# Identity products that nobody reads, put ahead of TensorE's waits in a four-layer hybrid network

### What is the reference?

```python
# x: (4, 16, 16, 192) float32; 12 heads of 16 channels
# layer 0: windowed attention (14 x 14, relative positions), then MLP 192 -> 768 -> 192
x = shortcut + window_attention(ln(x, norm1_g, norm1_b))
x = x + gelu(ln(x, norm2_g, norm2_b) @ mlp_w1 + mlp_b1) @ mlp_w2 + mlp_b2
# layer 1: rfft2, complex block MLP on the modes (relu, softshrink), irfft2
x = irfft2(block_mlp(rfft2(x))) + x
t = to_tokens(x)
# layer 2: causal attention in blocks of 64 tokens with rms norm and rotary, quantised MLP
t = t + L2_attn(ln(t)); t = t + L2_ffn(ln(t))
# layer 3: full attention, then 8 experts of 192 -> 384 -> 192, the top 2 per token
t = t + L3_attn(ln(t)); t = t + L3_ffn(ln(t))
```

### What does the change do?

A helper `keep_busy` issues products of the 128 x 128 identity (as weights) with the identity repeated four times (512 columns) into a PSUM bank that is free there; nothing reads what they write. It is called ahead of TensorE's waits for other engines in both passes: before each layer norm transpose, before evictions are awaited, before the last turn back of each attention, and between some units. Each pass issues 166 such products; the first layer norm's transposes issue 15 more in the first pass alone, 347 in all. Three waits are moved or added with it: the wait for `qr_ev` now stands ahead of the wait for `b_low`, ahead of the second block's queries there are waits for `sq2`, `ra2` and single steps of `qk2_ev`, and ahead of the fifth layer norm's transposes there is one for `f1_ev`. In the expert stage nothing is changed.

```diff
+            def keep_busy(products, bank):
+
+                for _ in range(products):
+                    mm(ps[:, bank, :], ident_r[:], ident_r[:].unsqueeze(1).to_broadcast([128, 4, 128]),
+                       start=True, stop=True)
+
-            def ln_transposes(it, L, tiles, src):
+            def ln_transposes(it, L, tiles, src, idle, bank):
 
                 for t in range(tiles):
+                    keep_busy(idle[t], bank)
                     pe.wait_ge(*L.at(it, t + 1))
...
                     w, tiles, _ = groups[g]
+                    if g == len(groups) - 1:
+                        keep_busy(2, 7)
                     pe.wait_ge(*A["oe"].at(it, g + 1))
...
-                for last in ln_transposes(it, ln1["yn"], TILES, yn1):
+                for last in ln_transposes(it, ln1["yn"], TILES, yn1, (0, 3, 3, 3, 6) if it == 0 else (0,) * TILES, 7):
                     last.then_inc(ln1["tr"].sem, 1)
+                keep_busy(7, 7)
                 pe.wait_ge(*ln1["yT"].at(it, 4))
...
+                pe.wait_ge(*qr_ev.at(it, 2 * TILES))
+                keep_busy(6, 3)
                 pe.wait_ge(*b_low.at(it, TILES))
                 for u in range(16, 24):
                     slot_unit(u)
+                    keep_busy(1, 3)
...
-                    if t == 0:
-                        pe.wait_ge(*qr_ev.at(it, 2 * TILES))
...
+                keep_busy(2, 7)
                 pe.wait_ge(*a0["at"].at(it, a0["at"].count))
...
+                keep_busy(3, 7)
                 channels_ready(a0["oT"], a0["oV"])
...
-                for last in ln_transposes(it, ln2["yn"], TILES, yn):
+                for last in ln_transposes(it, ln2["yn"], TILES, yn, (2, 3, 3, 3, 3), 7):
                     last.then_inc(ln2["tr"].sem, 1)
+                keep_busy(4, 7)
...
+                keep_busy(4, 0)
                 pe.wait_ge(*m1_ev.at(it, 12))
...
+                keep_busy(1, 7)
                 pe.wait_ge(*m2_ev.at(it, TILES))
...
+                keep_busy(1, 7)
                 pe.wait_ge(*dft_ev.at(it, 4))
...
+                keep_busy(2, 3)
                 pe.wait_ge(*c1_ev.at(it, 4))
...
+                keep_busy(4, 7)
                 pe.wait_ge(*c2_ev.at(it, 4))
...
                 def out_transposes(A):
+                    keep_busy(2, 7)
                     pe.wait_ge(*A["at"].at(it, A["at"].count))
...
+                    keep_busy(3, 7)
                     channels_ready(A["oT"], A["oV"])
...
-                for last in ln_transposes(it, ln3["yn"], NAT, yn):
+                for last in ln_transposes(it, ln3["yn"], NAT, yn, (3, 3, 3, 3), 6):
                     last.then_inc(ln3["tr"].sem, 1)
+                keep_busy(3, 6)
                 channels_ready(ln3["yT"], ln3["yV"])
                 qkv(qkv2_mm, l2_wqkv)
+                pe.wait_ge(*sq2.at(it, 2))
+                pe.wait_ge(*ra2.at(it, 3))
+                for t in range(1, NAT):
+                    keep_busy(3, 2)
+                    pe.wait_ge(*qk2_ev.at(it, 4 * t))
+                keep_busy(4, 2)
...
-                for last in ln_transposes(it, fq_b, NAT, yn):
+                for last in ln_transposes(it, fq_b, NAT, yn, (9, 6, 3, 3), 7):
                     last.then_inc(ln4["tr"].sem, 1)
+                keep_busy(3, 7)
...
                 for m in range(6):
+                    keep_busy(1, 0)
                     pe.wait_ge(*(hq_even, hq_odd)[m % 2].at(it, m // 2 + 1))
...
-                for last in ln_transposes(it, ln5["yn"], NAT, yn):
+                pe.wait_ge(*f1_ev.at(it, 6))
+                for last in ln_transposes(it, ln5["yn"], NAT, yn, (10, 3, 3, 3), 4):
                     last.then_inc(ln5["tr"].sem, 1)
+                keep_busy(3, 4)
...
-                for last in ln_transposes(it, ln6["yn"], NAT, a_tok):
+                for last in ln_transposes(it, ln6["yn"], NAT, a_tok, (2, 3, 3, 3), 7):
                     last.then_inc(ln6["tr"].sem, 1)
+                keep_busy(3, 7)
```

### Where does the old version spend its time?

One profiled execution on the slowest core, in us unless ns is written; L12 is line 12 of the kernel. 1 busy time (PEld: TensorE's weight loads), 2 busy tenths in 40 slices (PEclk: granted clock), 3 DMA queues, 4 the chain that ended last, 5 costly groups with the idle time before them and its releaser, 6 DMA issues.

```text
span 823.4 us, 11376 instructions
## 1 busy us (share of the span) xinstructions
PE 686.4 (83%) x4190; PEld 537.5 (65%) x4190; DVE 458.2 (56%) x1139; ACT 323.6 (39%) x667; POOL 232.2 (28%) x254
## 2 busy tenths in 40 slices
PE   1989978887955997889979987956994799999997
PEld 0567856565842775568866666833863688888886
DVE  3295859445557563295750346356655265656665
ACT  4674422105524562584422106523752323323230
POOL 5130031113432001030022114522001565657572
PEclk9988969976996898797978967976996799999999
DMA  8612010100000002120000130000000112122001
GB/s 236 162 45 68 2 55 1 39 1 0 2 1 0 2 1 59 41 83 1 2 1 4 36 141 4 1 1 1 0 2 1 72 72 72 73 72 73 1 1 38
DMA packets 15631, 30.15 MB, mean 37 GB/s; under 512 B 3097, under 2 KB 10538, under 8 KB 14553
## 3 DMA queue, kind: packets, MB, share of 16 engines
q1 hardware_dynamic: 15128, 29.27, 11.5%
q0 software_dynamic: 448, 0.17, 0.1%
HBM read 25.16 MB, written 4.27 MB: 36 GB/s over the span
## 4 chain that ended last, share of the span: by engine, by line
PE 69%; DVE 14%; ACT 8%; issue 4%; POOL 3%; SPq 1%; DMA 0%; DVEq 0%; ACTq 0%; POOLq 0%
PE ps L717 36%; PE ps L1174 5%; PE ps L1002 3%; PE ps L859 3%; POOL rstd L555 2%; PE ps L1177 2%; PE ps L734 2%; DVE yn L1521 2%; PE ps L1125 1%; PE ps L711 1%; PE ps L1108 1%; PE ps L817 1%; ACT shared_spec L1225 1%; PE ps L891 1%; ACT w_high L1431 1%
## 5 line engine op out<-in xcount | busy, mean ns | idle before, releaser
L555 POOL TENSOR_TENSOR rstd<-veps,half_neg 128x1 f32<-128x1 f32 x57 | 31.1, 553 | 347.5 <-DVE veps L1526 347.5
L1584 DVE TENSOR_REDUCE neg_max<-ps 98x2 fp32r<-98x392 f32 (+3 forms) x168 | 96.1, 577 | 57.3 <-PE ps L851 23.0
L1235 ACT ACTIVATE shared_work<-ps 128x512 f32<-128x512 f32 (+2 forms) x144 | 75.9, 531 | 75.5 <-PE ps L859 51.2
L717 PE MATMUL ps<-yP,w_high 128*128 128x512 f32 x288 | 83.1, 397 | 3.9 <-POOL w_low L658 3.0
L669 POOL TENSOR_TENSOR h_low<-he,h_high 128x512 fp32r<-128x512 f32 x48 | 61.9, 1293 | 64.1 <-DVE h_high L1836 49.7
L1440 ACT ACTIVATE silu<-ps 128x512 f32<-128x512 f32 x48 | 28.7, 598 | 117.0 <-PE ps L717 117.0
L1832 DVE TENSOR_TENSOR he<-ps,silu 128x512 f32<-128x512 f32 x48 | 33.1, 690 | 62.5 <-ACT silu L1440 44.5
L717 PEld LDWEIGHTS ps<-yP,w_high 128*128 128x128 f32 x288 | 53.3, 190 | 17.1 <-issue 4.3
L717 PE MATMUL ps<-yP,w_low 128*128 128x512 f32 x192 | 59.9, 394 | 0.0
L711 PE MATMUL ps<-ident,yn 128*96 128x128 f32 (+1 forms) x88 | 23.5, 387 | 42.8 <-DVE yn L1521 31.1
L1174 PE MATMUL ps<-d_parts,h_high 128*128 128x384 f32 x192 | 55.8, 359 | 0.0
(11 more groups left out here) (270 smaller groups left out, 1539.5 us busy)
## 6 DMA issues: line engine op xcount, KB each, us to landing
e_raw<-in_e_gu SPq DMA_DIRECT2D x8, 1152.0 KB, 5.2
e_down<-in_e_down SPq DMA_DIRECT2D x8, 288.0 KB, 5.5
rel_scratch<-shared_rows SPq DMA_DIRECT2D x8, 248.1 KB
x_in<-in_x SPq DMA_DIRECT2D x3, 480.0 KB, 3.3
shared_work<-in_l_wk SPq DMA_DIRECT2D x2, 576.0 KB
shared_work<-in_l_wq SPq DMA_DIRECT2D x2, 576.0 KB
w_l_w<-in_l_w SPq DMA_DIRECT2D x2, 576.0 KB, 7.9
shared_k_tok<-in_f_w SPq DMA_DIRECT2D x2, 576.0 KB, 5.2
```

What stands on the lines that cost most here:

```text
L555: nc.gpsimd.tensor_tensor(rstd[:, t:t + 1], veps[:, t:t + 1], half_neg[:, t:t + 1], ALU.pow).then_inc(L["rstd"].sem, 1)
L717: last = mm(o, lhsT, rhs, start=i == 0, stop=i == len(pairs) - 1)
L1235: nc.scalar.activation(PT[0:rows, u % RING, 0:cols], ps[0:rows, T_BANKS[u % 2], 0:cols], ACT.Exp, scale=-1.0).then_inc(A["ex"].sem, 1)
L1584: last = v.tensor_reduce(neg_max[r, i, 0:n], ps[r, S_BANKS[i % 2], c0:c0 + n * w].rearrange("p (n w) -> p n w", w=w), AX.X, ALU.min)
```

### How long did it take before?

| | |
|---|---|
| median of three runs | 821.67 us |
| the profiled execution's own time | 825.23 us |
| its span in the trace | 823.4 us |
| TensorE products (PE) | 686.4 us busy, 83%, 4190 instructions |
| TensorE weight loads (PEld) | 537.5 us, 65% |
| VectorE (DVE) | 458.2 us, 56% |
| ScalarE (ACT) | 323.6 us, 39% |
| GpSimd (POOL) | 232.2 us, 28% |
| mean granted TensorE clock | 0.88 |
| share of TensorE in the chain that ended last | 69% |

### What did the forecast say?

The prediction took TensorE, 686.4 of 823.4 us busy and 69% of the chain that ended last, as the bound. It summed 821.7 - 33 + 8 = 797 us and predicted 796 us, 8 times in 10 between 780 and 812.

### Did it help?

The edit saved 3.2% of the run time.

The changed kernel takes 797.81 us, the median of six runs (795.6 to 798.67), where the kernel before took 822.73 us on the same chip (six runs, 820.37 to 827.62). The ratio is 0.968 with a 95% interval of 0.965 to 0.971. The predicted 796 us, in a range of 780 to 812, is 1.8 us off.

What follows compares the result with a forecast made beforehand.

Steps and rivals of the forecast that it cites:

- half speed for 198 us: TensorE, outside the expert stage but its start: 0.12 x 2 x 823 = 198 us pass at the low clock, 0.50.
- 60% of 55 us, 33 us: Both passes: of 55 us that full clock would save on the chain, 60%, 33 us, is counted as won.
- TensorE's share of busy time at the low level: Low-clock time outside the router and experts' start: TensorE busy in about 70% of 178 us, 125 us.
- 178 us at the low level that it held within reach: The 198 us at low clock without some 20 in the router and the experts' start, whose long wait stays unfilled.
- The ratio behind the ceiling: Of 178 us at low clock, 125 us busy, 110 on the chain; at full clock 55 us would go.
- work that costs double: TensorE's work on the chain at low clock costs double, as in the second attention block's projections, 11.22 us.
- 8 us of overrun: Fillers overrunning by part of a product at some sixty waits, plus two waits standing earlier: 8 us of cost.
- the comparison of 1.5 us for each wait ahead of a layer norm transpose with 0.69 us for three fillers: Layer norm transposes: waits of 1.5 us each, 31.1 us in all, against three fillers of 0.69 us; most fillers hide.
- 33 - 8 = 25 us: Whole kernel: 33 us won through the clock less 8 us of overrun, from 821.7 us to 797 us.
- way to 835 us: Fillers too sparse to hold the clock, 0.46 us each, some 30 us of overrun; slower by over 1%: chance 0.05.

### Why was the prediction right, and where two of its terms were off?

**The main cause.** With identity products (below also called fillers) in its waits, TensorE's granted clock no longer falls in most of them, so the real products behind them run at full speed. Time at the low level, 0.50, went from 194.6 to 51.4 us, and the real products on the chain that ended last, some 3600 in both kernels, from 570.2 to 520.7 us. It is the work of the identity products and nothing else in the change: with the waits moved but no product issued the kernel took 826.2 us at a mean clock of 0.876, and with the same 347 products cut from 512 to 64 columns 824.5 us at 0.898, against 797.8 us at 0.966. With the 22 products a pass left out around a single layer norm, the clock fell to 0.50 there, the 32 products of the next projection took 10.45 and 12.68 us in the two passes instead of 8.01, and the kernel took 803.9 us. The Trainium skill, in "TensorE: Matmul & The Clock Gate", section "What's actually happening", says that the gate is set by how busy the engine has been recently. The trace agrees in direction: in the kernel before, the end of the windowed attention with 2.48 us of work in 4 us at full clock was followed by a clock of 0.56, and now 3.69 us there is followed by 1.00.

**What bounds the kernel where the change acts.** The prediction had TensorE at half speed for 198 us, outside the expert stage but for its start. That held: 194.6 us by windows (without the start, where the record shows no low level though the products were slow), and the expert stage, already at full clock but for its start, took 191.55 us before and 191.60 after. The whole gain of 27.3 us between the two profiled spans lies in the passes, 11.8 in the first and 15.5 in the second.

**What is won.** The prediction took 60% of 55 us, 33 us, because some waits would stay unfilled. TensorE's share of busy time at the low level, which it took as 70%, held: in the windows wholly at 0.50 it was busy for 94.8 of 132 us, 72%. The step that was mis-sized is the 60%: of the 178 us at the low level that it held within reach, 143 us went, 80%, and the real products on the chain shrank by 49.5 us, close to the whole 55. The ratio behind the ceiling was sound here: 55/178 is 0.31 us won for each us of low clock, and 49.5/143 is 0.35. It is no general price, as the kernel with 64-column products had some 37 us less at the low level than the one with none issued and only 2.3 us less of real products on its chain. The prediction also gave the 11.22 us of one group of 32 projection products as work that costs double. They now take 8.01 us, so the factor there is 1.4, since the clock rose while they ran.

**What it costs.** The prediction allowed 8 us of overrun. This too was mis-sized. The identity products hold 32.6 us of the chain, and the work of VectorE, ScalarE and GpSimd on it, whose place some of them took, is only 10.9 us less: 21.7 us net. The step that failed is the comparison of 1.5 us for each wait ahead of a layer norm transpose with 0.69 us for three fillers. The 1.5 us is a mean of 31.1 us over 21 waits, and one of them, that for the first layer norm, is 11.7 us long; the other 20 are 0.97 us each, and some are shorter than three fillers. The moved waits are a part of the cost too: with no product issued they alone took 3.6 us. Ahead of the transposes that follow the inverse DFT the waits in the kernel before were 0.38 and 0.70 us in the second pass, and three products are as long or longer. The chain of the changed kernel there, in the first pass (start us, us, what; L724 is the inverse DFT, L704 the fillers, L718 the transposes):

```profile
169.47 5.47 PE ps L724 x32
174.94 0.71 PE ps L704 x3
175.65 0.22 PE ps L718 x2
175.87 0.69 PE ps L704 x3
176.56 0.22 PE ps L718 x2
```

Two more such pairs follow, so all four bursts stand on the chain, and these transposes took 3.70 us from the end of the inverse DFT where they had taken 3.37, at half the clock. The place as a whole gained, since the inverse DFT ahead of them went from 8.39 to 5.47 us and the first products of the projections behind them from 7.50 us for 12 (0.63 us each) to 1.54 for 4 (0.39 us each).

**The sum.** 33 - 8 = 25 us was forecast, and 24.9 us was measured by the medians (27.3 us between the two traces, of which 49.5 - 21.7 = 27.8 accounts for all but small rests). Both terms were too small, by 16.5 and 13.7 us. That they cancelled was luck, and the right time rests in part on it.

**The other side.** The prediction's way to 835 us was that the fillers don't hold the clock and each costs 0.46 us. For the kernel as a whole it did not happen. It came true in one stage: where the bias slots are turned in the second pass, the clock fell at 356 us in spite of the fillers, five of them took 0.49 to 0.56 us each on the chain, and the stage went from 23.78 to 25.93 us. With the eight products between those units left out, the kernel took 795.5 us, not told apart from 797.8 by its interval; in the second pass the stretch became 2.6 us shorter, in the first it did not.

**Room in the waits.** Bursts of half the length gave 800.1 us, of twice the length 824.4 us in a single run. So the length chosen lies on a flat part. From 219 to 347 products the low clock falls by 27 us and the real products on the chain by 9.6 us, but 16.0 us of fillers come onto the chain and only 8.7 us of other engines' work leave it: 2.3 us are left, within what the intervals allow as nothing.

### What carries over to other kernels?

Where the granted clock falls in short waits ahead of long groups of products, products that nobody reads can pay, even when part of them runs on the chain: here 347 of 0.23 us bought 49.5 us of faster real products for 21.7 us of delay. Size each burst by the single wait that it stands in, from the trace, and not by the mean of its group, and look first whether the clock is low at the products behind it: bursts in stages that were at full clock changed little, and the one stage where the clock fell all the same took 2.15 us longer. Ask also whether half the length does nearly as well, as it did here. A burst is worth most where much work of real products follows it, since it is they that pay it back.

### What did the runs show that had not been expected?

With the identity products at 64 columns in place of 512 the page shows nearly the same TensorE busy time (719.1 against 718.1 us) and the same 4537 products, but a mean clock of 0.898 against 0.966; from TensorE's busy time in us the two kernels could not have been told apart. At the low clock three of the 64-column products took 0.48 us on the chain, more than half of the 0.70 us of three with 512 columns at full clock.

The clock also goes with the spread of one and the same kernel. In nineteen executions of the kernel before, with nothing changed, the fastest took 817.33 us at a mean clock of 0.905 and the slowest 828.54 us at 0.876. The changed kernel's six lie between 795.6 us at 0.970 and 798.67 us at 0.962.

A part of the first pass became 1.06 us slower, and the place is on VectorE. From the eviction behind the second layer norm's transposes to the reciprocal that follows, the chain took 11.99 us in the kernel before and 13.05 us in the changed one. In the kernel before, the instructions and times are (start us, us, engine, line, operation):

```profile
121.43 0.53 DVE L1472 TENSOR_SCALAR l_w2b<-w_l_w 96x192 f32<-96x192 f32 x1
121.91 2.65 POOL L591 MEMSET rounded_qb<- 64x3072 f32 x1
122.00 2.68 DVE L1473 COPY l_w2b<-w_l_w 96x192 f32<-96x192 f32 x1
```

and in the changed kernel:

```profile
117.76 2.65 POOL L591 MEMSET rounded_qb<- 64x3072 f32 x1
117.85 2.68 DVE L1505 TENSOR_SCALAR l_w2b<-w_l_w 96x192 f32<-96x192 f32 x1
120.47 2.65 POOL L593 MEMSET k_odd<- 64x3072 f32 x1
120.57 2.67 DVE L1506 COPY l_w2b<-w_l_w 96x192 f32<-96x192 f32 x1
```

The VectorE instruction that took 0.53 us in the kernel before, where it was nearly over when the GpSimd memset began, took 2.68 us beside that memset of 2.65 us, and ended 0.12 us after it. The copy behind it took 2.68 and 2.67 us, beside a memset in both kernels. In return a later VectorE instruction, the scaling of `wcos`, took 1.70 us in the kernel before and 0.27 us in the changed one. Which instructions meet the memsets depends on when the stage begins, and it began some 4 us earlier. The Trainium skill, in "GPSIMD Engine Reference", section "Specifications", says that GpSimd's interfaces to SBUF are shared with VectorE, with contention for VectorE instructions in a 2-port performance mode or with two SBUF inputs. The rows agree that the instruction was slow beside the memset, 2.68 against 0.53 us; no run here shows whether it was in such a mode.
